# Expert MLP: the first layer computed transposed, with W1 brought tile by tile

## The chip, the cores and the metric

The kernel runs on one core of a Trainium2 chip. The metric is the device time in microseconds of one execution, the median over several runs. The engines of the core are TensorE (PE; its weight loads are listed as PEld), VectorE (DVE), ScalarE (ACT), GpSimd (POOL) and SyncE (SP). Each takes its own instructions in order, and they meet in semaphores. SP computes nothing here: it reads registers, waits, and issues DMAs one after the other.

## The reference

Four layers follow each other on x of 128 x 32 rows of 128 numbers: a conditioned mixture of experts, a rotation, a transformer block with a bias of its own, and a domain adapter. The change concerns the experts of the first layer, all in float32:

```python
h_flat = h.reshape(-1, D)                       # 4096 rows, D = 128
probs = softmax(h_flat @ router_w, axis=-1)     # E = 8 experts
gates, idx = top_k(probs, TOPK)                 # TOPK = 2
gates = gates / gates.sum(-1, keepdims=True)
combine = zeros((N, E)).at[arange(N)[:, None], idx].add(gates)
hid = relu(einsum('nd,edf->nef', h_flat, exp_w1) + exp_b1)   # FF = 512
eout = einsum('nef,efd->ned', hid, exp_w2) + exp_b2
y = einsum('ned,ne->nd', eout, combine)
return x + y.reshape(x.shape)
```

Only the two experts of a row count, so the kernel computes those alone.

## The kernel before

**Three stages.** First the setup and the router: the rows are normalised, the router finds two experts per row, and POOL scatters each row's copies into a list in DRAM, `expert_in_rows`, sorted by expert (line 542). Then the expert stage: `LIST` = 71 tiles of 128 rows, each of one expert, run through that expert's MLP and go out to `expert_out_rows`. Then the rest, from line 582 on, gathers these rows and runs the other layers; the change doesn't touch it.

**SP's order in the setup.** SP issues every load of the program: the small ones (line 384), all experts' W1 in one DMA of 2 MB into the half of the buffer `EXP` that is called `W1E` (line 385), all experts' W2 into the other half (386), the experts' biases `B1E` in 4-byte pieces and `B2E` (389), two stores of zeros (393), the mask (394), and then in a loop 128 bias loads of 64 KB (397). After that it stores zeros behind each expert's rows (403, 404), reads the first four tiles' rows from the list `row_at` (406), waits until the scatters have landed, and loads the first four tiles (422).

**SP's order in the expert stage.** `load(place, d)` reads one number of `row_at` into a register (413), waits until the tile that had the slot four tiles ago was transposed (`e_T`), and issues a 64 KB load into `tile_in` (415). `store(place)` waits for `e_yc` and issues a 64 KB store from `tile_out` (419). After three more loads a loop of 16 turns of four tiles issues `load` for tile n + 7 and `store` for tile n in alternation; seven stores follow.

**The tile pipeline.** `tile_pipeline` calls a function `step` for each engine. A step works on several tiles at once: `ahead` on tile i + 1, `first` on i, `middle` on i - 1, `last` on i - 2. TensorE in a step transposes tile i + 1 (line 1276, into `PS`), transposes the four 128-column pieces of the hidden rows of tile i - 1 (1282), multiplies the transposed hidden pieces of tile i - 2 with W2 (1290, four matmuls, which appear as eight passes), and multiplies tile i + 1 with its expert's W1 (1299, 512 columns, two passes; its result goes to `W0` or `W1`, PSUM banks, printed as W). ScalarE copies the transposed tile to SBUF (719) and takes the ReLU of all 512 columns (723). VectorE copies the first layer's result out of PSUM (1030), adds the bias to the transposed pieces (1036), and adds the second layer's bias into `tile_out` (1044), after waiting until the slot's store of four tiles ago has landed (`tile_st`). `hold(eng, sig, g)` is the wait for signal `sig` of tile g; where the tile number is a register, it costs its engine an instruction (line 324). TensorE gets its experts' numbers from `eight_at`, one number for a turn of four tiles.

Of the kernel before, what the change touches and what calls it, by code (L numbers as in the profile page):

```python
# [14 lines left out]
P = 128  # L15
# [23 lines left out]
def build(nc, a, out):  # L39
# [22 lines left out]
    REGION = B * S + P  # L62
    SPARE = 8
    assert (LIST - 3) % 4 == (LIST - 7) % 4 == 0 and LIST - 2 * NT < SPARE

    wud = nc.dram_tensor("expert_up_rows", [(NX + 1) * A, D], F32, kind="Internal").ap()
    hrows = nc.dram_tensor("expert_in_rows", [NE * REGION + SPARE * P, D], F32, kind="Internal").ap()
    yrows = nc.dram_tensor("expert_out_rows", [LIST * P, D], F32, kind="Internal").ap()

    with ExitStack() as ctx:  # L70
# [14 lines left out]
        W1E = EXP[:, 0:NE * FF].rearrange("p (e f) -> p e f", e=NE)  # L85
# [16 lines left out]
        def part(n):  # L102
# [65 lines left out]
        row_at = sb("row_at", [P, LIST], I32); expert_at = sb("expert_at", [P, LIST], I32); pair_at = sb("pair_at", [P, LIST + 3], I32); eight_at = sb("eight_at", [P, (LIST - 3) // 4], I32)  # L168
# [12 lines left out]
        pairf = hid[:, 0, 1, GN // 2 + P:GN // 2 + P + LIST + 3]  # L181
# [110 lines left out]
        def tile_pipeline(eng, step):  # L292


            step(Place(-1, 1), True, False, False, False)
            step(Place(-1, 2), True, True, False, False)
            step(Place(-1, 3), True, True, True, False)
            with eng.Fori(0, (LIST - 3) // 4) as j:
                for q in range(4):
                    step(Place(j, q), True, True, True, True)  # L300
            j = (LIST - 3) // 4
            step(Place(j, 0), False, True, True, True)
            step(Place(j, 1), False, False, True, True)
            step(Place(j, 2), False, False, False, True)
# [37 lines left out]
        out_view = out.rearrange("(t b) s d -> (b s) t d", b=BT)  # L342
        bias_view = a["fside_Bx16xSxS_0"].rearrange("b h q k -> b q h k")

        @block.sync
        def _(sp):
# [38 lines left out]
            sp.dma_start(W1E[:, :, :], a["L0_cond_exp_w1"].rearrange("e d f -> d e f")).then_inc(ld_exp, 16)  # L385
# [26 lines left out]
            def load(place, d):  # L412
                row = sp.value_load(row_at[0:1, bass.ds(place.at(d), 1)], min_val=0, max_val=NE * REGION + (SPARE - 1) * P)
# [224 lines left out]
        def _(act):  # L638
# [6 lines left out]
            for sig in (a_row, e_in, e_relu):  # L645
# [69 lines left out]
            def step(place, ahead, first, middle, last):  # L715
# [75 lines left out]
        def _(dve):  # L791
# [8 lines left out]
            for sig in (placed, e_hc, e_add, e_yc, r_x, c_sc):  # L800
# [677 lines left out]
```

## Time and profile before

| | us |
|---|---|
| median of 3 runs (724.32 to 731.45) | 728.23 |
| span of the profiled execution | 728.0 |
| router and setup, up to the first tile load's issue | 155.8 |
| expert stage, up to the last tile store's issue | 344.5 |
| the rest | 383.5 |
| TensorE busy in the span | 502.0 (69%) |
| VectorE, ScalarE, GpSimd busy | 422.8, 262.9, 320.9 |

The span runs from the first to the last instruction of one execution, whose own time is one of the three; the median is 0.2 us above the span. The third to fifth lines cut the span at SP's issues in the timeline, and the fifth is the difference to its end. Busy times are unions of instructions; SP has none, since issuing a DMA, reading a register and waiting are not counted as busy. What SP does must be read from its timeline and its waits.

### The profile page before, as it was taken

What the parts mean: (1) busy time and instruction counts of PE and PEld (TensorE: products, weight loads), DVE (VectorE), ACT (ScalarE), POOL (GpSimd) and SP (SyncE); (2) the same over time, 40 slices, a digit from 0 to 9 for tenths busy, and PEclk for the clock granted to TensorE, in tenths of its full rate; (3) what the DMA queues carried; (4) which work ended last, traced back from release to release, by engine and by line L of the source; (5) the groups of instructions that cost most, each with busy time, mean ns of one, the idle gap of its engine ahead of it and who ended that gap; (6) DMA issues with size and microseconds to landing.
All of it is one profiled execution on the core that took longest, in us unless ns stands there. A gap on an engine that the chain in (4) does not pass through costs nothing.

```text
span 728.0 us, 17300 instructions
## 1 busy us (share of the span) xinstructions
PE 502.0 (69%) x5185; PEld 355.6 (49%) x5186; DVE 422.8 (58%) x1252; ACT 262.9 (36%) x454; POOL 320.9 (44%) x433
## 2 busy tenths in 40 slices
PE   0333333029999999998056689787988888888573
PEld 0122222006677677775025557465666656565442
DVE  0588886806666666665246374756586666553502
ACT  0621222003333333332022455563728364655140
POOL 3777767567995000000557181725454463221200
PEclk9999999999999999999558888988979798999775
DMA  5597777633211111111111010000000010000000
GB/s 138 113 254 142 145 134 145 124 105 94 76 54 51 50 53 51 54 50 33 29 30 27 6 31 15 24 12 23 23 23 23 18 28 16 2 16 2 14 1 15
DMA packets 119190, 40.92 MB, mean 56 GB/s; under 512 B 86702, under 2 KB 113186, under 8 KB 119138
## 3 DMA queue, kind: packets, MB, share of 16 engines
q1 hardware_dynamic: 113906, 29.43, 18.4%
q0 software_dynamic: 5232, 10.77, 5.3%
q8 instruction: 36, 0.59, 0.3%
q14 instruction: 16, 0.13, 0.1%
HBM read 27.90 MB, written 12.27 MB: 55 GB/s over the span
## 4 chain that ended last, share of the span: by engine, by line
PE 36%; issue 20%; SPq 16%; POOL 11%; DVE 8%; ACT 6%; DMA 1%; POOLq 1%; DVEq 0%
PE W L1290 10%; PE W L1299 9%; SPq L397 8%; POOL ROOM L582 6%; PE PS L1282 4%; SPq L389 2%; POOL EXP L591 2%; ACT EXP L770 2%; SPq L384 2%; PE PS L1276 2%; SPq L380 2%; PE W L1432 2%; PE W L1433 1%; POOL big L608 1%; DVE st L819 1%
## 5 line engine op out<-in xcount | busy, mean ns | idle before, releaser
L591 POOL TENSOR_TENSOR EXP<-EXP,mx 128x512 f32<-128x512 f32 x32 | 33.6, 1051 | 111.8 <-DVE mx L1089 111.6
L1290 PE MATMUL W<-EXP,hid 128*128 x568 | 78.2, 281 | 1.7 <-ACT hid L723 1.0
L723 ACT ACTIVATE hid<-hid 128x512 f32<-128x512 f32 x71 | 44.7, 630 | 91.0 <-DVE hid L1036 91.0
L1299 PE MATMUL W<-EXP,ROOM 128*128 x142 | 75.7, 616 | 1.3 <-issue 1.3
L542 POOL DMA_INDIRECT expert_in_rows<-ROOM,pos_g x64 | 63.9, 998 | 24.2 <-issue 18.7
L1290 PEld LDWEIGHTS W<-EXP,hid 128*128 128x128 f32 x568 | 68.9, 191 | 9.0 <-issue 8.9
L582 POOL DMA_INDIRECT ROOM<-expert_out_rows,pos_g x64 | 62.8, 981 | 20.1 <-issue 17.4
L1030 DVE COPY hid<-W 128x512 f32<-128x512 f32 x71 | 49.1, 691 | 35.8 <-PE W L1299 33.4
L1036 DVE TENSOR_TENSOR hid<-PS,B1E 128x512 f32<-128x512 f32 x71 | 49.1, 691 | 24.3 <-issue 15.6
L572 POOL COPY EXP<-vm 128x64 f32<-128x64 f32 x2 | 0.4, 230 | 116.0 <-PE W L1290 116.0
L1331 PE MATMUL W<-wv,EXP 128*32 128x128 f32 x1024 | 38.9, 292 | 7.6 <-DVE EXP L1097 7.6
L1086 DVE TENSOR_TENSOR EXP<-PS,BIAS 128x512 f32<-128x512 f32 x32 | 22.0, 688 | 37.8 <-PE PS L1322 37.8
L1282 PE MATMUL PS<-ident_rw,hid 128*128 128x128 f32 x284 | 43.5, 276 | 0.1
L1353 PE MATMUL W<-ROOM,w 128*128 128x512 f32 x64 | 42.8, 807 | 0.9 <-ACT ROOM L755 0.9
L1347 PE MATMUL W<-EXP 128*32 128x36 f32 x1024 | 33.5, 214 | 12.4 <-ACT EXP L734 7.2
L1282 PEld LDWEIGHTS PS<-ident_rw,hid 128*128 128x128 f32 x284 | 32.8, 142 | 17.7 <-issue 15.8
L738 ACT ACTIVATE EXP<-EXP 128x512 f32<-128x512 f32 x32 | 20.1, 629 | 58.2 <-POOL EXP L591 58.1
L1347 PEld LDWEIGHTS W<-EXP 128*32 128x32 f32 x1024 | 30.7, 123 | 18.3 <-ACT EXP L730 8.9
L719 ACT ACTIVATE ROOM<-PS 128x128 f32<-128x128 f32 x71 | 19.7, 277 | 54.7 <-PE PS L1276 53.3
L569 POOL TENSOR_TENSOR BIAS<-BIAS,ot x32 | 39.4, 1262 | 0.0
L1276 PE MATMUL PS<-ident_rw,ROOM 128*128 128x128 f32 x71 | 20.7, 291 | 26.7 <-DMA ROOM<-expert_in_rows 24.9
L633 POOL TENSOR_TENSOR rstd<-ve,half 128x4 f32<-128x4 f32 x8 | 8.5, 1067 | 68.1 <-DVE ve L824 68.1
(276 smaller groups left out, 1089.7 us busy)
## 6 DMA issues: line engine op xcount, KB each, us to landing
BIAS<-fside_Bx16xSxS_dram SPq DMA_DIRECT2D x128, 64.0 KB
ROOM<-expert_in_rows SPq DMA_DIRECT2D x71, 64.0 KB
expert_out_rows<-ROOM SPq DMA_DIRECT2D x71, 64.0 KB, 1.5
EXP<-L_cond_exp_w_dram SPq DMA_DIRECT2D x1, 2048.0 KB, 10.8
out_dram<-ot SPq DMA_DIRECT2D x8, 256.0 KB, 2.3
expert_in_rows<-ROOM,pos_g POOLq DMA_INDIRECT x64
ROOM<-expert_out_rows,pos_g POOLq DMA_INDIRECT x64, 2.6
w<-L_cond_W_dram SPq DMA_DIRECT2D x2, 256.0 KB
```

The source lines that it names most:

```text
L397: sp.dma_start(BIAS[S * b:S * b + S, bass.ds(t, 1), :, :].rearrange("p o h k -> p (o h) k"), bias_view[bass.ds(t * BT + b, 1), :, :, :].re ...
L542: pool.indirect_dma_start(out=hrows[:, :], out_offset=bass.IndirectOffsetOnAxis(ap=pos_g[:, c, k, t:t + 1], axis=0), in_=hrow[:, c, t, 0:D ...
L582: pool.indirect_dma_start(out=Y[:, k, t, :], out_offset=None, in_=yrows[:, :], in_offset=bass.IndirectOffsetOnAxis(ap=pos_g[:, 0, k, t:t + ...
L591: pool.tensor_tensor(Sc[:, c, :, :], Sc[:, c, :, :], bc(mx[:, c, :], S), ALU.subtract).then_inc(c_sub.sem, 1)
L723: act.activation(hd, hd, ACT.Relu).then_inc(e_relu.sem, 1)
L1030: dve.tensor_copy(hid[:, 0, c, :], W[c][:, :]).then_inc(e_hc.sem, 1)
L1036: dve.tensor_tensor(hid[:, 0, 2 + c, :].rearrange("p (c n) -> p c n", c=FC), PS[:, c, :].rearrange("p (c n) -> p c n", c=FC), bc(B1E[:, ba ...
L1282: ins = pe.transpose(PS[:, c, k * P:(k + 1) * P], hid[:, 0, c, k * P:(k + 1) * P], ident[:, :])
L1290: ins = pe.matmul(W[2 + c][:, 0:P], hid[:, 0, 2 + c, k * P:(k + 1) * P], W2E[:, bass.ds(last_expert, 1), k, :].rearrange("p o d -> p (o d) ...
L1299: pe.matmul(W[c][:, :], tile_inT[:, c, :], W1E[:, bass.ds(first_expert, 1), :].rearrange("p o f -> p (o f)"), start=True, stop=True).then_ ...
L1347: ins = pe.matmul(bank(f"C{s}")[S * b:S * b + S, j * GV:(j + 1) * GV], PT[:, j, b * S:b * S + S], VB[:, s % 2, b, j, :], start=True, stop= ...
L1353: pe.matmul(bank(f"F{c}")[:, :], w1[:, c * P:(c + 1) * P], h2T[:, :], start=True, stop=True).then_inc(d_f.sem, 1)
```

## The change

The first layer is computed as its transpose: a 128 x 128 piece of W1 is the stationary operand and the transposed tile moves, four times per tile, so that the hidden rows come out of TensorE already transposed. Two pieces land in a `W` bank and two in a `PS` bank. VectorE adds the bias and takes the maximum with zero on the first two (`e_low`), ScalarE does the ReLU with the bias on the other two (`e_high`). The four transposes, VectorE's copy and its 512-column add are gone, and the pipeline has one step less: `ahead`, `up`, `down`.

W1 is no longer loaded whole. `W1T` has four slots of one expert's W1, and `load` brings 256 KB for each tile, from the expert that follows from the tile's row (`REGION` is now 8192, so the expert is `row // REGION`). This DMA waits until the tile that had the slot was multiplied (`e_h`). TensorE reads only the number of the second layer's expert.

```diff
-        W1E = EXP[:, 0:NE * FF].rearrange("p (e f) -> p e f", e=NE)
+        W1T = EXP[:, 0:4 * FF].rearrange("p (c f) -> p c f", c=4)
...
-            sp.dma_start(W1E[:, :, :], a["L0_cond_exp_w1"].rearrange("e d f -> d e f")).then_inc(ld_exp, 16)
             sp.dma_start(W2E[:, :, :, :], a["L0_cond_exp_w2"].rearrange("e (c p) d -> p e c d", p=P)).then_inc(ld_exp, 16)
...
                 hold(sp, e_T, place.at(d - 4))
                 sp.dma_start(tile_in[:, place.slot(d), :], hrows[bass.ds(row, P), :]).then_inc(tile_ld[place.slot(d)], 16)
+                hold(sp, e_h, place.at(d - 4))
+                sp.dma_start(W1T[:, place.slot(d), :], up_view[bass.ds(row // REGION, 1), :, :].rearrange("o d f -> (o d) f")).then_inc(w1_ld[place.slot(d)], 16)
...
             for c, row in enumerate(first_rows):
                 sp.dma_start(tile_in[:, c, :], hrows[bass.ds(row, P), :]).then_inc(tile_ld[c], 16)
+                sp.dma_start(W1T[:, c, :], up_view[bass.ds(row // REGION, 1), :, :].rearrange("o d f -> (o d) f")).then_inc(w1_ld[c], 16)
```

ScalarE:

```diff
-                if middle:
-                    hold(act, e_add, place.at(-1))
-                    hd = hid[:, 0, 2 + place.slot(-1) % 2, :]
-                    act.activation(hd, hd, ACT.Relu).then_inc(e_relu.sem, 1)
+                if up:
+                    c = place.slot(0)
...
+                    expert = act.value_load(expert_at[0:1, bass.ds(place.at(0), 1)], min_val=0, max_val=NE - 1)
+                    hold(act, e_h, place.at(0))
+                    if not (isinstance(place.j, int) and place.at(0) < 4):
+                        hold(act, e_y, place.at(-4))
+                    act.sem_inc(passed["Activation"])
+                    for k in range(FC // 2, FC):
+                        ins = act.activation(hid[:, 0, c, k * P:(k + 1) * P], PS[:, c % 2, k % 2 * P:(k % 2 + 1) * P], ACT.Relu,
+                                             bias=B1E[:, bass.ds(expert, 1), k:k + 1].rearrange("p o c -> p (o c)"))
+                    ins.then_inc(e_high.sem, 1)
```

VectorE:

```diff
-                    dve.tensor_copy(hid[:, 0, c, :], W[c][:, :]).then_inc(e_hc.sem, 1)
...
-                    dve.tensor_tensor(hid[:, 0, 2 + c, :].rearrange("p (c n) -> p c n", c=FC), PS[:, c, :].rearrange("p (c n) -> p c n", c=FC),
-                                      bc(B1E[:, bass.ds(expert, 1), :].rearrange("p o c -> p (o c)"), P), ALU.add).then_inc(e_add.sem, 1)
...
+                    for k in range(FC // 2):
+                        ins = dve.tensor_scalar(hid[:, 0, c, k * P:(k + 1) * P], W[c % 2][:, k * P:(k + 1) * P],
+                                                B1E[:, bass.ds(expert, 1), k:k + 1].rearrange("p o c -> p (o c)"), 0.0, ALU.add, ALU.max)
+                    ins.then_inc(e_low.sem, 1)
```

TensorE:

```diff
+                if up:
+                    c = place.slot(0)
+                    pe.wait_ge(w1_ld[c], place.round(0) * 16 + 16)
+                    hold(pe, e_in, place.at(0))
+                    hold(pe, e_low, place.at(-2))
+                    hold(pe, e_high, place.at(-2))
                     for k in range(FC):
-                        ins = pe.transpose(PS[:, c, k * P:(k + 1) * P], hid[:, 0, c, k * P:(k + 1) * P], ident[:, :])
-                    ins.then_inc(e_hT.sem, 1)
+                        half_of = (W[c % 2], PS[:, c % 2, :])[k // 2]
+                        ins = pe.matmul(half_of[:, k % 2 * P:(k % 2 + 1) * P], W1T[:, c, k * P:(k + 1) * P], tile_inT[:, c % 2, :], start=True, stop=True)
+                    ins.then_inc(e_h.sem, 1)
...
-                    c = place.slot(1) % 2
-                    hold(pe, e_hc, place.at(-1))
-                    hold(pe, e_in, place.at(1))
-                    pe.sem_inc(passed["PE"])
-                    pe.matmul(W[c][:, :], tile_inT[:, c, :], W1E[:, bass.ds(first_expert, 1), :].rearrange("p o f -> p (o f)"), start=True, stop=True).then_inc(e_h.sem, 1)
```

On SP, in the loop of the expert stage, one tile stands in a row like this before. ISA is a register instruction; a wait in brackets belongs to the instruction that it follows.

```order
L413 ISA
L413 TENSOR_LOAD row_at
L413 ISA x2
L415 ISA [waits e_T]
L415 DMA ROOM<-expert_in_rows 128x128
L324 REGISTER_ALU
L419 ISA [waits e_yc]
L419 DMA expert_out_rows<-ROOM 128x128
```

And like this now:

```order
L413 ISA
L413 TENSOR_LOAD row_at
L413 ISA x2
L415 ISA [waits e_T]
L415 DMA ROOM<-expert_in_rows 128x128
L417 ISA [waits e_h]
L417 DMA EXP<-L_cond_exp_w_dram 128x512
L324 REGISTER_ALU
L421 ISA [waits e_yc]
L421 DMA expert_out_rows<-ROOM 128x128
```

W1's issue, with a register instruction that waits for `e_h`, now stands between the tile's load and the store of the tile seven places earlier; EXP is the buffer of `W1T`.

On TensorE, where one tile's work in the loop meets the next one's, this stands before: the end of a second layer, the first layer, the input's transpose, the hidden rows' transposes, the next second layer.

```order
L1290 ISA
L1290 MATMUL W<-EXP,hid 128x128
L324 REGISTER_ALU [waits e_hc]
L1299 ISA [waits e_in]
L1299 MATMUL W<-EXP,ROOM 128x512
L1276 MATMUL PS<-ident_rw,ROOM 128x128 [waits e_in,tile_ld1]
L1282 MATMUL PS<-ident_rw,hid 128x128 [waits e_hc,e_add]
L1282 MATMUL PS<-ident_rw,hid 128x128 x3
L1290 ISA [waits e_yc,e_relu]
```

And this now:

```order
L1302 ISA
L1302 MATMUL W<-EXP,hid 128x128
L1284 MATMUL PS<-ident_rw,ROOM 128x128 [waits e_in,tile_ld1]
L324 REGISTER_ALU [waits w1_ld0]
L1293 MATMUL W<-ROOM,EXP 128x128 [waits e_high,e_low,e_in]
L1293 MATMUL W<-ROOM,EXP 128x128
L1293 MATMUL PS<-ROOM,EXP 128x128 x2
L1302 ISA [waits e_yc,e_low,e_high]
L1302 MATMUL W<-EXP,hid 128x128
```

The first layer has moved from the step's end to the place of the transposes, in four matmuls with pieces of EXP as weights, behind a wait for its slot's DMA (`w1_ld`), and the second layer waits for both halves of the hidden rows.

## Rows read from the trace of the kernel before

**Rows 1.** Windows, 240 to 340 us: length, busy us (instructions) by engine, clock, DMA.
```profile
240.00:340.00 100.00, 99.07 (x602) 70.91 (x600) 66.94 (x121) 35.78 (x80) 0.00 (x0) 1.00 0.17 50
```

**Rows 2.** Timeline of TensorE over one tile: start us, us, instruction.
```profile
240.14 0.27 PE L1276 MATMUL PS<-ident_rw,ROOM 128*128 128x128 f32 x1
240.25 0.60 PE L1282 MATMUL PS<-ident_rw,hid 128*128 128x128 f32 x4
240.69 1.06 PE L1290 MATMUL W<-EXP,hid 128*128 x8
241.58 1.02 PE L1299 MATMUL W<-EXP,ROOM 128*128 x2
242.44 0.27 PE L1276 MATMUL PS<-ident_rw,ROOM 128*128 128x128 f32 x1
```

**Rows 3.** Timeline of SyncE's queue: two tile loads, four tiles apart.
```profile
229.02 0.34 SPq L415 DMA_DIRECT2D ROOM<-expert_in_rows  x1
239.07 0.34 SPq L415 DMA_DIRECT2D ROOM<-expert_in_rows  x1
```

**Rows 4.** Waits of SyncE, 200 to 326 us: total us, times, longest us.
```profile
SPq L419 <- DVE ROOM L1044: 30.0, 50, 0.7
```

**Rows 5.** Timeline of SyncE's queue, 28 to 52 us.
```profile
29.95 0.43 SPq L385 DMA_DIRECT2D EXP<-L_cond_exp_w_dram  x1
30.59 0.76 SPq L386 DMA_DIRECT2D EXP<-L_cond_exp_w_dram  x1
31.39 12.89 SPq L389 DMA_DIRECT2D B1E<-L_cond_exp_b_dram  x1
44.32 4.30 SPq L389 DMA_DIRECT2D B2E<-L_cond_exp_b_dram  x1
...
50.78 3.98 SPq L397 DMA_DIRECT2D BIAS<-fside_Bx16xSxS_dram  x1
```

**Rows 6.** Timeline, 144 to 158 us: pad stores and the first four tile loads.
```profile
144.96 8.32 SPq L404 DMA_DIRECT2D expert_in_rows<-hBD  x8
...
155.83 1.93 SPq L422 DMA_DIRECT2D ROOM<-expert_in_rows  x4
```

**Rows 7.** Timeline, 136 to 145 us: what else the expert tiles need.
```profile
136.30 1.12 POOL L542 DMA_INDIRECT expert_in_rows<-ROOM,pos_g  x1 [0.30 <-issue]
...
144.39 0.24 DVE L1021 TENSOR_SCALAR widx<-domx,acf 128x32 uint32<-128x32 f32 x1
```

**Rows 8.** Timeline of SyncE's queue at the end of the stage.
```profile
326.84 0.34 SPq L415 DMA_DIRECT2D ROOM<-expert_in_rows  x1
328.02 16.82 SPq L419 DMA_DIRECT2D expert_out_rows<-ROOM  x8
```

**Rows 9.** Groups by line and shape: busy us, mean ns, idle before.
```profile
L1290 PE MATMUL W<-EXP,hid 128*128 x568 | 78.2, 281 | 1.7 <-ACT hid L723 1.0 <-issue 0.6
...
L719 ACT ACTIVATE ROOM<-PS 128x128 f32<-128x128 f32 x71 | 19.7, 277 | 54.7 <-PE PS L1276 53.3
```

**Rows 10.** Timeline, the first layer's first matmul of the stage.
```profile
159.12 2.07 PE L1299 MATMUL W<-EXP,ROOM 128*128 x2 [0.64 <-issue]
```

**Rows 11.** DMA issues: KB each as printed, median us to landing.
```profile
expert_out_rows<-ROOM SPq DMA_DIRECT2D x71, 64.0 KB, 1.5
EXP<-L_cond_exp_w_dram SPq DMA_DIRECT2D x1, 2048.0 KB, 10.8
out_dram<-ot SPq DMA_DIRECT2D x8, 256.0 KB, 2.3
...
X<-x_dram SPq DMA_DIRECT2D x1, 0.5 KB, 9.9
...
EXP<-L_cond_exp_w_dram SPq DMA_DIRECT2D x1, 0.5 KB, 17.8
```

**Rows 12.** Windows of 4 us after the stage (PEclk: granted clock).
```profile
348.00:352.00 4.00, 0.00 (x0) 0.00 (x0) 0.00 (x0) 0.00 (x0) 2.87 (x3) 0.50 0.19 49
...
468.00:472.00 4.00, 2.49 (x42) 1.50 (x42) 2.17 (x5) 3.35 (x7) 3.09 (x4) 1.00 0.19 49
```

More of the change, by code:

```diff
@@ L342, in build @@
         out_view = out.rearrange("(t b) s d -> (b s) t d", b=BT)
+        up_view = a["L0_cond_exp_w1"]
         bias_view = a["fside_Bx16xSxS_0"].rearrange("b h q k -> b q h k")
@@ L643, in step @@
                 ins.then_inc(act_set, 1)
-            for sig in (a_row, e_in, e_relu):
+            for sig in (a_row, e_in, e_high):
                 sig.open(act)
@@ L713, in _, with step @@
             act.activation(g2[:, :], m2[:, :], ACT.Exp).then_inc(gate_act, 1)
-            def step(place, ahead, first, middle, last):
+            def step(place, ahead, up, down):
                 if ahead:
@@ L798, in step @@
                 dve.wait_ge(dve_set, n[0])
-            for sig in (placed, e_hc, e_add, e_yc, r_x, c_sc):
+            for sig in (placed, e_low, e_yc, r_x, c_sc):
                 sig.open(dve)
@@ L962, in _ @@
             then(dve.tensor_scalar(jump[:, :], tiles[:, :], -float(P), float(REGION), ALU.mult, ALU.add))
+            then(dve.tensor_scalar(jump[:, NE - 1:NE], tiles[:, NE - 1:NE], -float(P), float(LAST_REGION), ALU.mult, ALU.add))
             then(dve.tensor_tensor(passed_end, bc(seq[:, :], NE), ends[:, :].unsqueeze(1).broadcast_to([P, LIST, NE]), ALU.is_ge))
@@ L1183, in mark @@
                 assert n[0] == at, (n[0], at)
-            for sig in (a_T, a_rT, e_T, e_h, e_hT, e_y, f_u):
+            for sig in (a_T, a_rT, e_T, e_h, e_y, f_u):
                 sig.open(pe)
@@ L1259, in _, with step @@
             hold(pe, placed, NG - 1, 3)
-            pe.wait_ge(ld_exp, 32)
-            eight = [None]
-            def step(place, ahead, first, middle, last):
+            pe.wait_ge(ld_exp, 16)
+            four = [None]
+            def step(place, ahead, up, down):
                 if isinstance(place.j, int):
-                    two = pe.value_load(pair_at[0:1, place.at(1):place.at(2)], min_val=0, max_val=NE * NE - 1)
+                    expert = pe.value_load(expert_at[0:1, place.at(-1):place.at(0)], min_val=0, max_val=NE - 1) if down else None
                 else:
                     if place.q == 0:
-                        eight[0] = pe.value_load(eight_at[0:1, bass.ds(place.j, 1)], min_val=0, max_val=NE ** 8 - 1)
-                    two = eight[0] // NE ** (2 * place.q) % (NE * NE)
-                first_expert, last_expert = two // NE, two % NE
+                        four[0] = pe.value_load(four_at[0:1, bass.ds(place.j, 1)], min_val=0, max_val=NE ** 4 - 1)
+                    expert = four[0] // NE ** place.q % NE
                 if ahead:
@@ L1288, in step @@
+                if down:
+                    c = place.slot(-1)
+                    hold(pe, e_low, place.at(-1))
+                    hold(pe, e_high, place.at(-1))
+                    hold(pe, e_yc, place.at(-3))
                     pe.sem_inc(passed["PE"])
                     for k in range(FC):
-                        ins = pe.matmul(W[2 + c][:, 0:P], hid[:, 0, 2 + c, k * P:(k + 1) * P], W2E[:, bass.ds(last_expert, 1), k, :].rearrange("p o d -> p (o d)"),
+                        ins = pe.matmul(W[2 + c % 2][:, 0:P], hid[:, 0, c, k * P:(k + 1) * P], W2E[:, bass.ds(expert, 1), k, :].rearrange("p o d -> p (o d)"),
@@ L1291, in step @@
                                         start=(k == 0), stop=(k == FC - 1))
                     ins.then_inc(e_y.sem, 1)
-                if ahead:
-                    c = place.slot(1) % 2
-                    hold(pe, e_hc, place.at(-1))
-                    hold(pe, e_in, place.at(1))
-                    pe.sem_inc(passed["PE"])
-                    pe.matmul(W[c][:, :], tile_inT[:, c, :], W1E[:, bass.ds(first_expert, 1), :].rearrange("p o f -> p (o f)"), start=True, stop=True).then_inc(e_h.sem, 1)
```

80 lines of the change are left out of this document (35 added, 45 removed).

## Prediction, made before the changed kernel ran

> **What bounds the kernel now.** The page's slices show where TensorE is full: the expert stage, roughly 158 to 344 us. I read it first by windows: from 240 to 340 us TensorE is busy 99.07 of 100 us at a granted clock of 1.00, with VectorE at 67 and ScalarE at 36 [rows 1]. One tile in the timeline of TensorE, start to start: input transposed 0.11 us, four transposes of the hidden rows 0.44, eight passes of the second layer 0.89, two passes of the first layer 0.86, together 2.30 [rows 2]; over a loop turn, with its register work, the mean is (239.07 - 229.02) / 4 = 2.51 us [rows 3]. A reader who stops here takes TensorE for the only limit.
>
> The second view is SyncE, which is not in the busy times since it only issues. Its waits give 30.0 us in 50 tiles, 0.60 us per tile, for VectorE's last add [rows 4]; for the tile loads it waits no time that the view lists. So SyncE has work of its own for 2.51 - 0.60 = 1.91 us per tile, for one register read and two DMA issues. The change gives it a third.
>
> The third view is what stands before the stage. The chain of waits lies on SyncE from 31 to 156 us: B1E's issue holds it 12.89 us and B2E's 4.30, and only then come the bias loads from 50.78 on [rows 5], then eight pad stores at a mean pace of (8.32 - 0.33) / 7 = 1.14 us, then the first tile load at 155.83 [rows 6]. What else this load needs was there earlier: the last scatter was issued by 137.4; VectorE's setup ends at 144.6 [rows 7].
>
> **The change, part by part.** The stage counts from the first tile load's issue to the last store's: 155.83 to 328.02 + 16.82 - 0.33 = 344.5 [rows 6, 8], 188.7 us.
>
> TensorE: out go the four transposes (0.44) and the 512-column first layer (0.86); in come four 128-column matmuls in two passes each, the form of the second layer, 0.89 [rows 2, 9]. Net -0.41 us per tile, 2.51 to 2.10, 29 us over 71 tiles if TensorE stayed the limit. The new matmul could differ from its sister only by its operands' places, so 0.86 to 0.97; no gain below that.
>
> SyncE: each tile adds one register instruction with a wait and one issue of W1. No row shows this DMA. Four loads back to back, register work included, take (1.93 - 0.33) / 3 = 0.53 us each [rows 6]; a pad store with its own register read takes 1.14, and bounds it from above. It has no read of its own, so I take 0.55, near the lower row. Below 0.50 I see no reason. SyncE then needs 1.91 + 0.55 = 2.46 us per tile (2.41 to 3.05), more than TensorE's 2.10. **SyncE becomes the limit**, almost at the old pace, and TensorE will stand waiting for W1.
>
> What is still won is the end. Now the last tile load goes out at 326.84 and the last store at 344.5 [rows 8], 17.7 us later, since TensorE is four tiles behind the loads. With SyncE as limit TensorE runs close behind them. Sum of the new stage: eight first issues 8 x 0.53 = 4.2; three loads with register read and W1, 3 x (1.14 + 0.55) = 5.1; 1.0 (0 to 3) for waits on the first tiles, because TensorE starts at half speed (a first layer takes 2.07 us there [rows 10] against 1.02 [rows 2]); 64 turns x 2.46 = 157.4; then, past the last turn's own store, W1's landing 2.3 (256 KB [rows 11]), one up and two downs 3 x 0.89, the add and its hops 0.8, less 0.6 for that store, 5.2. Together 172.9 against 188.7: **-15.8 us**.
>
> A rule of the Trainium skill speaks against bringing W1 in pieces: "DMA: Bandwidth & Descriptors", Rules for kernel authors, wants 1 MiB or more per DMA. By that page's fit of 2.0 us plus bytes at 436 GB/s (Anatomy of one DMA, for GpSimd's path), 256 KB would land in an estimated 2.6 us where the row has 2.3, and my time would be 0.3 us later.
>
> As bandwidth, the new traffic is 384 KB per 2.46 us, 160 GB/s; 2 MB landed in 10.8 us, 194 GB/s [rows 11]. It fits, and four slots give it some 8 us.
>
> Setup: W1's 2 MB load leaves SyncE's queue. It landed 10.8 us after issue, W2's 17.8 [rows 11]; X, as large as W2 and alone on the queue, 9.9. So W1 cost those behind it 17.8 - 9.9 = 7.9 us, or 10.8 - 2.3 = 8.5 by its own landing. B1E's issue stood behind both, so it and everything after it on SyncE moves up by 8.0 (5 to 9.9). Nothing new stands ahead of it, so a loss is excluded. The first tile load moves to 147.8. Next late would be the scatters: 137.4 plus a landing of 1.5 to 2.3, so 8 us of cover are left. VectorE's setup at 144.6, which ScalarE now waits for too, is needed only about 3 us after that load. **-8.0 us**.
>
> ScalarE: out goes one 512-column pass, in come two of about 0.28 (as its 128-column copy [rows 9]) and a register read of about 1.14 - 0.53 = 0.61 [rows 6]. With the copy that is 1.5 us per tile, hidden under 2.46; were the tile period 2.10, it would still be. VectorE trades two 512-column passes for two of 128 columns, and was busy 67 of 100 us before [rows 1]: zero. The list building loses a few small steps off SyncE's path: zero.
>
> A wait is added: W1's issue waits until the matmuls that read its slot are done, and behind it on SyncE stand this turn's store and the next turns' loads. A store that is late keeps VectorE from its add four tiles on, and behind that add wait the next hidden halves. It lands about 0.6 + 1.5 us after W1's issue [rows 11]; the add needs it about when W1 itself has landed and been used, 2.3 + 0.89. One microsecond of cover: zero; without it, about 1 us in each tile.
>
> **Sum.** 728.0 - 15.8 - 8.0 = 704.2 for the profiled span; the median of the runs is 728.23, 0.2 above it, so 704.4. About 1%, 7.3 us, is what a measurement of this kernel can tell from no change.
>
> **The rivals.**
> TensorE stays the limit, if W1's issue overlaps SyncE's other work: 29 us less 2 for the first W1's landing, plus 8.0: 728.2 - 35 = 693. For it: TensorE's 99%. Against: SyncE's issues stand one behind the other in all rows. The Trainium skill's "DMA: Bandwidth & Descriptors", Issuing engines are not separate DMA queues, calls an issue's time "usually small relative to the DMA itself"; by it, this rival would hold. The trace has 0.53 us of issue for 1.5 us of landing, which is not small three times in 2.46 us.
>
> The start doesn't move, because B1E's 4-byte pieces themselves, not W1 before them, hold the issue: 712. Against: B2E's issue too ends only when W2 has landed (30.6 + 17.8 = 48.4 against 44.3 + 4.3 = 48.6 [rows 5, 11]).
>
> W1's issue is dear, say 0.84 us, between the two bounds: 64 x 0.29 = 18.6 more, 723.
>
> The clock falls, and it becomes slower: TensorE idles 0.36 us in each tile, and after idling it had 0.50 granted, 1.2 of 2.4 GHz [rows 12]. At half speed a tile takes 2 x (0.11 + 0.89 + 0.89) = 3.8 us. With half the tiles there the mean is 3.13, 64 x 0.67 = 43 us more: 747. It decides from 28% of the tiles on (0.37 of 1.34). Against: 4 us with TensorE busy 2.49 had the full clock [rows 12], less than the 85% here.
>
> **How the numbers follow.** Forecast 0.55 (698 to 712), TensorE-bound 0.15, no shift 0.10, dear issue 0.11, clock 0.09. Range 690 to 722: it holds the forecast, most of the TensorE case, the unmoved start and the cheaper half of the dear issue, and leaves out the clock. Faster by over 1%, below 721: 0.55 + 0.15 + 0.10 = 0.80. Within 1%: the dear issue and a little of the clock, 0.12. Slower: 0.08.
>
> **What the profile after would show.** SyncE waits for nobody in the loop, tile loads 2.46 us apart; TensorE waits for a DMA into EXP in nearly every tile, its share 80 to 88%; B1E's issue takes about 5 us; first tile load near 148, last store near 321, 6 to 7 us after the last load; clock 1.00 throughout. Wrong would be: SyncE still waiting for VectorE (then TensorE bounds), an issue of W1 well over 0.4 us, or second-layer passes of twice the length.

## The result, and the profile after

The changed kernel takes 716.59 us (median of 4 runs, 713.45 to 718.75), and the kernel before, run beside it, 729.59 (724.32 to 731.45). The medians lie 13.0 us apart; the ratio estimated from all these runs is 0.9847, 95% interval 0.9801 to 0.9893, which is 11.2 us of 729.59. A second measurement later gave 716.03 against 728.70, ratio 0.9828 (0.9799 to 0.9858). Faster by more than 1%, inside the range of 690 to 722, but only about half of the 23.8 us that the sum gave, and 12.2 us above its 704.4.

The profiled execution took 715.17 us, its span is 713.4 against 728.0. Three stretches account for the 14.6 us between the two spans, each of a single execution. To have one end that every kernel shares, I count the stage here to GpSimd's first gather behind it, which follows the landing of the last store (346.95 in the kernel before).

| stretch | before, us | after, us | difference |
|---|---|---|---|
| start of the span to the first tile load | 155.83 | 148.25 | -7.6 |
| first tile load to the first gather | 191.1 | 185.1 | -6.0 |
| first gather to the end | 381.1 | 380.1 | -1.0 |

The first line answers [rows 5, 6]. SyncE's timeline after, a row being start, duration, line, what the DMA moves and how many were issued in a row:

```profile
30.42 0.76 SPq L386 DMA_DIRECT2D EXP<-L_cond_exp_w_dram  x1
31.22 5.22 SPq L389 DMA_DIRECT2D B1E<-L_cond_exp_b_dram  x1
36.48 4.36 SPq L389 DMA_DIRECT2D B2E<-L_cond_exp_b_dram  x1
...
42.96 11.13 SPq L397 DMA_DIRECT2D BIAS<-fside_Bx16xSxS_dram  x11
...
137.17 8.07 SPq L404 DMA_DIRECT2D expert_in_rows<-hBD  x8
148.25 0.36 SPq L424 DMA_DIRECT2D ROOM<-expert_in_rows  x1
148.88 0.34 SPq L425 DMA_DIRECT2D EXP<-L_cond_exp_w_dram  x1
```

B1E's issue took 12.89 us and takes 5.22. The bias loads begin 7.8 us earlier, and 7.6 us of this shift arrive at the first tile load.

In the stage, the windows from 200 to 320 us answer [rows 1]:

```profile
core 0: us, PE busy (x) PEld busy (x) DVE busy (x) ACT busy (x) POOL busy (x), PEclk, DMA share, GB/s
200.00:320.00 120.00, 104.42 (x803) 93.79 (x803) 42.48 (x142) 43.00 (x143) 26.47 (x22) 1.00 0.57 155
```

TensorE fell from 99% to 87% busy at the same full clock: it is no longer the limit. SyncE's timeline shows what is [rows 3]; one iteration of four turns and the first load of the next:

```profile
232.38 0.34 SPq L415 DMA_DIRECT2D ROOM<-expert_in_rows  x1
232.99 0.33 SPq L417 DMA_DIRECT2D EXP<-L_cond_exp_w_dram  x1
233.72 0.35 SPq L421 DMA_DIRECT2D expert_out_rows<-ROOM  x1
234.92 0.35 SPq L415 DMA_DIRECT2D ROOM<-expert_in_rows  x1
235.50 0.33 SPq L417 DMA_DIRECT2D EXP<-L_cond_exp_w_dram  x1
236.12 0.36 SPq L421 DMA_DIRECT2D expert_out_rows<-ROOM  x1
...
242.50 0.34 SPq L415 DMA_DIRECT2D ROOM<-expert_in_rows  x1
```

The four turns take 10.12 us, 2.53 each. SyncE's own waits, from 160 to 325 us, are all in these two rows, where [rows 4] had 30.0 us:

```profile
SPq L421 <- DVE ROOM L1053: 1.2, 1, 1.2
SPq L417 <- PE PS L1293: 0.3, 2, 0.2
```

The first is one store, at 166.25 us, that waits for VectorE's add; after it every turn is SyncE's own work. Over all 64 turns the mean from tile load (L415) to W1 (L417) is 0.583 us, from W1 to the store (L421) 0.625, from the store to the next load 1.343 (a store is followed by the next register read, and in each fourth turn by the loop's return: 1.69 instead of 1.20). Together 2.551 us.

The waits of all engines from 200 to 300 us (total, times, longest) show something that the sum had at nothing:

```profile
ACT hid L734 <- PE PS L1293: 35.2, 40, 1.0
DVE ROOM L1053 <- DMA expert_out_rows<-ROOM: 30.6, 40, 1.2
DVE hid L1044 <- PE W L1302: 30.3, 35, 1.3
...
PE PS L1284 <- DMA ROOM<-expert_in_rows: 3.0, 5, 0.6
```

VectorE stands idle 0.77 us before its last add in every tile, until the store that frees its buffer has landed. The store needs 2.4 us to land where it needed 1.5 [rows 11]:

```profile
expert_out_rows<-ROOM SPq DMA_DIRECT2D x71, 64.0 KB, 2.4
```

A wait of TensorE for W1 isn't listed at all, and one for a tile load in 5 of 40 tiles.

The end of the stage, from the timeline (the store row is all of the last eight):

```profile
321.27 0.33 SPq L417 DMA_DIRECT2D EXP<-L_cond_exp_w_dram  x1
321.80 9.39 SPq L421 DMA_DIRECT2D expert_out_rows<-ROOM  x8
...
324.61 0.29 DVE L1053 TENSOR_TENSOR ROOM<-W,B2E 128x128 f32<-128x128 f32 x1 [0.83 <-DMA expert_out_rows<-ROOM]
325.64 0.68 PE L1293 MATMUL W<-ROOM,EXP 128*128 128x128 f32 x4 [0.36 <-issue]
...
328.19 0.61 DVE L1044 TENSOR_SCALAR hid<-W,B1E 128x128 f32<-128x128 f32 x2 [1.14 <-PE W L1302]
...
329.11 1.15 PE L1302 MATMUL W<-EXP,hid 128*128 x8 [1.38 <-DVE hid L1044]
...
330.54 0.29 DVE L1053 TENSOR_TENSOR ROOM<-W,B2E 128x128 f32<-128x128 f32 x1 [1.04 <-PE W L1302]
```

From the last W1's issue to its tile's up matmuls pass 4.4 us, not the landing's 2.3. In between lies the store issued at 321.80, for which the add at 324.61 waits, and behind that add VectorE's queue of register reads, relus and adds. The last store goes out at 321.80 + 9.39 - 0.35 = 330.84 and the first gather starts at 333.32.

### The profile page after: what moved, and what is told of

Read it like the earlier page. It is cut to its first block, busy times and chain, and to the rows that moved or that the text cites. A ratio compares the mean times of both kernels' runs of the same rounds, so it can differ in the third digit from the quotient of the medians.

```text
span 713.4 us, 18281 instructions
## 1 busy us (share of the span) xinstructions
PE 473.2 (66%) x5327; PEld 367.3 (51%) x5328; DVE 365.4 (51%) x1249; ACT 262.8 (37%) x526; POOL 321.6 (45%) x433
## 4 chain that ended last, share of the span: by engine, by line
PE 27%; SPq 23%; issue 20%; POOL 11%; DVE 8%; ACT 7%; DMA 2%; DVEq 1%; POOLq 0%; ACTq 0%
SPq L397 8%; PE W L1302 5%; POOL ROOM L585 5%; PE W L1293 3%; PE PS L1293 2%; POOL EXP L594 2%; PE W L1358 2%; SPq L385 2%; PE W L1412 2%; PE W L1437 2%; ACT EXP L783 2%; PE W L1438 2%; SPq L413 2%; SPq L417 2%; SPq L421 2%
## 5 line engine op out<-in xcount | busy, mean ns | idle before, releaser
L1302 PE MATMUL W<-EXP,hid 128*128 x568 | 79.7, 283 | 10.2 <-issue 4.7
L1044 DVE TENSOR_SCALAR hid<-W,B1E 128x128 f32<-128x128 f32 x142 | 43.3, 346 | 72.2 <-PE W L1302 46.1
L734 ACT ACTIVATE hid<-PS,B1E 128x128 f32<-128x128 f32 x142 | 44.3, 363 | 65.0 <-PE PS L1293 62.0
L1053 DVE TENSOR_TENSOR ROOM<-W,B2E 128x128 f32<-128x128 f32 x71 | 20.7, 292 | 51.4 <-DMA expert_out_rows<-ROOM 45.4
L1293 PE MATMUL W<-ROOM,EXP 128*128 128x128 f32 x284 | 46.4, 287 | 0.4 <-issue 0.4
L1293 PE MATMUL PS<-ROOM,EXP 128*128 128x128 f32 x284 | 43.8, 277 | 0.0
L1336 PEld LDWEIGHTS W<-wv,EXP 128*32 128x32 f32 x1024 | 29.1, 116 | 22.2 <-DVE EXP L1106 17.5
L1352 PE MATMUL W<-EXP 128*32 128x36 f32 x1024 | 32.0, 210 | 11.8 <-ACT EXP L747 7.2
L1293 PEld LDWEIGHTS W<-ROOM,EXP 128*128 128x128 f32 x284 | 38.0, 194 | 3.6 <-issue 1.8
L1358 PE MATMUL W<-ROOM,w 128*128 128x512 f32 x64 | 39.2, 745 | 0.9 <-ACT ROOM L768 0.9
```

Of the source, the lines that this page charges most:

```text
L734: ins = act.activation(hid[:, 0, c, k * P:(k + 1) * P], PS[:, c % 2, k % 2 * P:(k % 2 + 1) * P], ACT.Relu, bias=B1E[:, bass.ds(expert, 1), ...
L1044: ins = dve.tensor_scalar(hid[:, 0, c, k * P:(k + 1) * P], W[c % 2][:, k * P:(k + 1) * P], B1E[:, bass.ds(expert, 1), k:k + 1].rearrange(" ...
L1293: ins = pe.matmul(half_of[:, k % 2 * P:(k % 2 + 1) * P], W1T[:, c, k * P:(k + 1) * P], tile_inT[:, c % 2, :], start=True, stop=True)
L1302: ins = pe.matmul(W[2 + c % 2][:, 0:P], hid[:, 0, c, k * P:(k + 1) * P], W2E[:, bass.ds(expert, 1), k, :].rearrange("p o d -> p (o d)"), s ...
L1336: ins = pe.matmul(bank(f"V{s}")[S * h:S * h + S, b * D:(b + 1) * D], xmT[:, par, lo:lo + S], wv4[:, h, :, :, :].rearrange("d j h v -> d (j ...
L1352: ins = pe.matmul(bank(f"C{s}")[S * b:S * b + S, j * GV:(j + 1) * GV], PT[:, j, b * S:b * S + S], VB[:, s % 2, b, j, :], start=True, stop= ...
```

## The experiments

My theory after the result: SyncE's issues set the turns, and the miss is W1's issue (0.625, not 0.55) plus a tail lengthened by the stores' landing. Rivals: the stores' landing sets the pace itself, through VectorE; the bytes of W1 do; the earlier start gave all the gain. Each kernel ran beside the kernel before, whose medians in the four later measurements were 728.4, 726.9, 728.7 and 728.3 us. The ratios are estimated from all runs of a measurement and can differ a little from the quotient of the medians. The traces first in one table: first tile load, first gather, the time between, and the mean of 63 turns from the loop's first tile load to its last.

| kernel | first load | first gather | stage, us | turn, us | time, us | ratio (95%) |
|---|---|---|---|---|---|---|
| before | 155.83 | 346.95 | 191.1 | | 728.2 | 1 |
| before, W1 late | 148.62 | 339.61 | 191.0 | | 723.13 | 0.9916 (0.9885 to 0.9946) |
| before, paired stores | 155.66 | 346.49 | 190.8 | | 725.39 | 0.9974 (0.994 to 1.0009) |
| after | 148.25 | 333.32 | 185.1 | 2.55 | 716.59 | 0.9847 (0.9801 to 0.9893) |
| after, again | 147.42 | 332.30 | 184.9 | 2.55 | 716.03 | 0.9828 (0.9799 to 0.9858) |
| after, big W1 load kept | 155.93 | 340.75 | 184.8 | | 722.15 | 0.9907 (0.987 to 0.9944) |
| after, loads cut in two | 147.82 | 391.49 | 243.7 | 3.39 | 771.42 | 1.0595 (1.0541 to 1.065) |
| after, stores earlier | 147.34 | 329.61 | 182.3 | 2.50 | 713.21 | 0.98 (0.976 to 0.9839) |
| after, half of W1 | 148.87 | 331.80 | 182.9 | 2.53 | 713.78 | 0.9814 (0.9771 to 0.9856) |
| after, W1 four times only | 147.79 | 318.79 | 171.0 | | 699.08 | 0.9628 (0.9584 to 0.9673) |
| after, ScalarE stores | 148.28 | 326.05 | 177.8 | 2.37 | 706.81 | 0.9709 (0.9658 to 0.976) |
| the same, behind relu | 147.93 | 320.20 | 172.3 | 2.27 | 701.08 | 0.9651 (0.9605 to 0.9697) |
| the same, eight tiles a loop | 147.69 | 320.23 | 172.5 | 2.31 | 701.55 | 0.9624 (0.9588 to 0.9661) |
| after, paired stores | 147.81 | 318.58 | 170.8 | 2.27 | 700.62 | 0.9614 (0.9579 to 0.965) |

### The two halves of the gain, apart

In the kernel before, the 2 MB load of W1 moves behind the bias loads; nothing else changes.

```diff
-sp.dma_start(W1E[:, :, :], a["L0_cond_exp_w1"].rearrange("e d f -> d e f")).then_inc(ld_exp, 16)
 sp.dma_start(W2E[:, :, :, :], a["L0_cond_exp_w2"].rearrange("e (c p) d -> p e c d", p=P)).then_inc(ld_exp, 16)
...
+sp.dma_start(W1E[:, :, :], a["L0_cond_exp_w1"].rearrange("e d f -> d e f")).then_inc(ld_exp, 16)
 sp.wait_ge(pads_ready, 1)
```

> The kernel before with nothing changed but the place of W1's 2 MB load: it stands behind the 128 bias loads instead of ahead of W2's. Theory (W1's bytes held B1E's issue and so all of SyncE's later issues): B1E's issue takes 5 us instead of 12.9, the first tile load goes out at about 148 instead of 155.8, the rest is as before: 722 us against 729.6. Rival (B1E's own 4-byte pieces hold the issue): first tile load at 155.8, 729.6 us.

In the changed kernel the 2 MB load is put back where it was, unused, and is waited for.

```diff
+sp.dma_start(EXP[:, 0:NE * FF].rearrange("p (e f) -> p e f", e=NE), a["L0_cond_exp_w1"].rearrange("e d f -> d e f")).then_inc(ld_exp, 16)
 sp.dma_start(W2E[:, :, :, :], a["L0_cond_exp_w2"].rearrange("e (c p) d -> p e c d", p=P)).then_inc(ld_exp, 16)
...
+sp.wait_ge(ld_exp, 32)
...
-pe.wait_ge(ld_exp, 16)
+pe.wait_ge(ld_exp, 32)
```

> The changed kernel with the whole 2 MB load of W1 left at its old place, its data unused. Theory: B1E's issue takes 12.9 us again, the first tile load goes out at about 155.8 instead of 148.3, the expert stage keeps its 182.6 us: 724 us against 716.6. Rival (the earlier start is not due to W1's load): 717 us.

723.13 and 722.15 us, both as the theory had it. The table shows the parts apart: the late load moves the first tile load to 148.62 and leaves the stage at 191.0; the kept load leaves the first tile load at 155.93 and the stage at 184.8. The ratios multiply to 0.9824, and the whole change measured 0.9847 and 0.9828. Both halves are real, and they add. That the load is what held B1E's issue is shown too: it takes 5.26 us with W1 late, 12.20 with it kept. Of the 7.3 us by which the late load moves the first gather, the medians show 5.3; the stretch behind the stage was 0.8 us longer in that trace, and the rest is less than the runs scatter.

### One more issue on SyncE

Each tile load, the first four too, is cut into two DMAs of 64 rows, and TensorE waits for both; bytes and order stay.

```diff
-sp.dma_start(tile_in[:, place.slot(d), :], hrows[bass.ds(row, P), :]).then_inc(tile_ld[place.slot(d)], 16)
+sp.dma_start(tile_in[0:P // 2, place.slot(d), :], hrows[bass.ds(row, P // 2), :]).then_inc(tile_ld[place.slot(d)], 16)
+sp.dma_start(tile_in[P // 2:P, place.slot(d), :], hrows[bass.ds(row + P // 2, P // 2), :]).then_inc(tile_ld[place.slot(d)], 16)
```

> The changed kernel with each tile's 64 KB load cut into two of 64 rows: one more issue on SyncE per tile, the same bytes, no further wait. Theory (SyncE's issues set the pace of the expert stage): tile loads go from 2.53 to about 3.07 us apart, the stage grows by 64 x 0.54 = 35 us, 751 us in all against 716.6. Rival A (the store's landing, for which VectorE's last add waits, sets the pace): 2.53 stays, 717 us. Rival B (the DMA engines' traffic sets it): 2.53 stays, 717 us.

771.42 us, in the theory's direction and 20 us beyond its figure. SyncE's timeline, one turn:

```profile
236.10 0.50 SPq L415 DMA_DIRECT2D ROOM<-expert_in_rows  x1
236.80 0.47 SPq L416 DMA_DIRECT2D ROOM<-expert_in_rows  x1
237.49 0.40 SPq L418 DMA_DIRECT2D EXP<-L_cond_exp_w_dram  x1
238.17 0.36 SPq L422 DMA_DIRECT2D expert_out_rows<-ROOM  x1
239.39 0.50 SPq L415 DMA_DIRECT2D ROOM<-expert_in_rows  x1
```

The two halves take 0.70 and 0.69 us, each more than the whole load's 0.58, and W1's part is longer too, so a turn has some 0.8 us more (3.39 in the mean, against 2.55). Over 71 tiles that is the 58.6 us by which the stage grew. A DMA more, with not one byte more, is paid in full: SyncE is the limit. TensorE's granted clock was 1.00 here too, from 240 to 300 us, with 40.65 of the 60 us busy.

### Stores from ScalarE

The stores leave SyncE's queue; ScalarE's step issues the store of the tile two before, ahead of its relu.

```diff
 def step(place, ahead, up, down):
+    if not isinstance(place.j, int) or place.at(-2) >= 0:
+        store(place, -2)
     if up:
...
 load(Place(j, q + 1), 4)
-store(Place(j, q - 2))
```

> The changed kernel with the tile stores issued by ScalarE instead of SyncE, each two tiles after its add. Theory: SyncE's turn falls from 2.53 to about 1.9 us, TensorE with 2.10 becomes the limit, the stage shrinks by 64 x 0.43 = 27 us: 690 us against 716.6. Rival A (store landing): the add still waits for a store that takes 2.4 us to land, though it is issued sooner; the pace changes by at most 0.1 us, 710 to 717 us. Rival B (traffic): pace unchanged, 717 us.

706.81 us, between the two. SyncE's turn fell only to 2.37 us, and now it waits for the up matmuls, from 200 to 300 us:

```profile
SPq L417 <- PE PS L1293: 18.9, 21, 1.4
```

ScalarE's timeline shows one thing that may keep TensorE from its own pace:

```profile
245.15 0.63 ACT L733 ACTIVATE hid<-PS,B1E 128x128 f32<-128x128 f32 x2 [1.26 <-PE PS L1293]
245.67 0.28 ACT L719 ACTIVATE ROOM<-PS 128x128 f32<-128x128 f32 x1
246.67 0.34 ACTq L713 DMA_DIRECT2D expert_out_rows<-ROOM  x1
247.87 0.63 ACT L733 ACTIVATE hid<-PS,B1E 128x128 f32<-128x128 f32 x2 [1.93 <-PE W L1302]
```

The store at 246.67 goes out 0.72 us after the copy ahead of it, 0.16 after the end of VectorE's add of 246.22 to 246.51, and the relu behind it can only come after it. So the store goes behind the relu:

```diff
 def step(place, ahead, up, down):
-    if not isinstance(place.j, int) or place.at(-2) >= 0:
-        store(place, -2)
     if up:
...
         ins.then_inc(e_high.sem, 1)
+    if not isinstance(place.j, int) or place.at(-2) >= 0:
+        store(place, -2)
```

> The stores are on ScalarE's queue as in the run of 706.8 us, but behind the bias and relu of the turn and not ahead of them, so that ScalarE no longer holds relu back while it waits for VectorE's add of two tiles before. Theory (that wait at the loop's return, 0.7 us in every fourth turn, and what follows from it, makes up most of 2.38 against 2.10 us a tile): turns of 2.15 to 2.25 us, 695 to 699 us. Rival (TensorE's own return of the loop, or SyncE's wait for the buffers, holds 2.38 us): 705 to 708 us.

701.08 us, again between: 2.27 us a turn, somewhat over half of the way from 2.37 to the middle of the 2.15 to 2.25 expected, and 5.5 us less in the stage. Holding relu back behind the store was a good part of what was left, and not all.

### Stores two turns earlier

SyncE issues the store of tile n + 2 where it issued that of tile n: two stores go out ahead of the loop and two fewer behind it, and the count of instructions stays.

```diff
+for i in range(2):
+    store(Place(0, i - 2))
 with sp.Fori(0, (LIST - 7) // 4) as j:
     for q in range(4):
         load(Place(j, q + 1), 4)
-        store(Place(j, q - 2))
+        store(Place(j, q))
```

> SyncE issues the store of each tile two turns earlier, so that it has landed well before VectorE's add four tiles later needs its buffer; number and kind of SyncE's instructions per turn stay. Theory (SyncE's own issue time sets the loop; VectorE's wait for the store's landing only lets the tiles run later behind their loads, which is paid once, at the end): the turns stay at 2.53 us, the time from the last W1 issue to the first gather falls by about 2 us, total about 714.5 us beside 716.6 for the kernel after. Rival (the store's landing of 2.4 us sets the pace through VectorE): with that wait gone the turns fall to 2.1 to 2.3 us, total 700 to 705 us. A second rival (the store's transfer is not waited for in any way that counts): 716.6 us.

713.21 us. VectorE's wait for the store is gone from the list (what it waits for before its adds now are matmuls, 18.3 us before 37 adds, so that even there 0.49 us are idle before each), and the turn went from 2.55 only to 2.50: the landing does not set the pace. The stage is 2.6 to 2.8 us shorter, 1.5 of it after the last W1 (7.8 us to the last add at 326.83, where it was 9.3). That rests on the traces alone: the ratio of this run doesn't part from the two of the changed kernel (0.98 against 0.9847 and 0.9828).

### W1 without its bytes, and without its issue

From the fifth tile on only half of W1's columns are loaded:

```diff
-sp.dma_start(W1T[:, place.slot(d), :], up_view[bass.ds(row // REGION, 1), :, :].rearrange("o d f -> (o d) f")).then_inc(w1_ld[place.slot(d)], 16)
+sp.dma_start(W1T[:, place.slot(d), 0:FF // 2], up_view[bass.ds(row // REGION, 1), :, 0:FF // 2].rearrange("o d f -> (o d) f")).then_inc(w1_ld[place.slot(d)], 16)
```

> Leaves out part of the work: from the fifth tile on only 256 of W1's 512 columns are loaded per tile, the other half of the buffer is stale. The issues stay, the bytes of the W1 transfer halve. Theory (SyncE's issue sets the pace, bytes are hidden): turns of 2.53 us, 716 us, at most 1 us less from the end. Rival (bytes count, by the queue behind which the stores land, 2.4 us instead of the 1.5 us before): landing near 1.9 us, turns of 2.3 us, total 702 to 706 us.

The turn is 2.53 us and W1's share of it, to the store, 0.625 as before: the bytes don't set the pace. The stage lost 2.1 us, more than the one allowed, about half of it in one early turn: a store issue of 1.71 us at 166.25 in the changed kernel, 0.67 here, since its wait for VectorE's add fell from 1.2 to 0.4 us. What the bytes do lengthen is the store's landing: from 200 to 300 us the add that waits for a store begins 2.67 us after that store's issue in the changed kernel (median of 40) and 2.04 us after it here.

The other half of that question takes the issue away as well:

```diff
-hold(sp, e_h, place.at(d - 4))
-sp.dma_start(W1T[:, place.slot(d), :], up_view[bass.ds(row // REGION, 1), :, :].rearrange("o d f -> (o d) f")).then_inc(w1_ld[place.slot(d)], 16)
...
-pe.wait_ge(w1_ld[c], place.round(0) * 16 + 16)
+pe.wait_ge(w1_ld[c], 16)
```

> Leaves out part of the work: after the first four tiles no W1 is loaded, and the later tiles use the first four tiles' W1 (wrong weights). It prices all that the repeated W1 loads cost. Theory (each costs SyncE 0.62 us per turn, and below that the loop meets the limit that the kernel with stores on ScalarE showed, 2.38 us a tile): turns of 2.3 to 2.4 us, 64 x 0.15 to 0.23 plus some 4 us of the fill and tail, 698 to 704 us. Rival (TensorE's 2.10 us is the next limit): 64 x 0.43, 686 to 689 us. Rival (the loads are hidden, the loop has another limit): 716 us.

699.08 us: 14.1 us less in the stage, as the theory said. Half of the bytes was worth 2.1 of them; the issue, with the other half, 11.9.

### Fewer issues, same bytes, in both kernels

On top of the earlier stores, two tiles go out in one DMA of 128 KB, every second turn.

```diff
-def store(place):
-    hold(sp, e_yc, place.at(0))
-    sp.dma_start(yrows[bass.ds(place.at(0) * P, P), :], tile_out[:, place.slot(0), :]).then_inc(tile_st[place.slot(0)], 16)
+def store(place, n=2):
+    c = place.slot(0)
+    hold(sp, e_yc, place.at(n - 1))
+    sp.dma_start(yrows[bass.ds(place.at(0) * P, n * P), :].rearrange("(t p) d -> p t d", p=P), tile_out[:, c:c + n, :]).then_inc(tile_st[c // 2], 16)
...
-        store(Place(j, q))
+        if q % 2:
+            store(Place(j, q - 1))
```

> As the run with earlier stores (713.2 us), but SyncE stores two tiles with one DMA of 128 KB, every second turn: same bytes, half as many store issues. Theory (issues on SyncE set the pace; one costs some 0.6 us): 0.3 us less a turn, 2.2 us, or the 2.28 to 2.31 us at which the loop met its next limit; 64 x 0.2 to 0.3 = 13 to 19 us less, 694 to 700 us. Rival (bytes or the landing of the stores set it): no faster than 713 us.

700.62 us, 2.27 us a turn, within a microsecond of the theory's range. The store now stands in every second turn only:

```profile
237.35 0.34 SPq L415 DMA_DIRECT2D ROOM<-expert_in_rows  x1
237.93 0.33 SPq L417 DMA_DIRECT2D EXP<-L_cond_exp_w_dram  x1
238.47 0.41 SPq L422 DMA_DIRECT2D expert_out_rows<-ROOM  x1
239.71 0.34 SPq L415 DMA_DIRECT2D ROOM<-expert_in_rows  x1
240.29 0.33 SPq L417 DMA_DIRECT2D EXP<-L_cond_exp_w_dram  x1
241.47 0.33 SPq L415 DMA_DIRECT2D ROOM<-expert_in_rows  x1
```

2.36 us from load to load with a store, 1.76 without; the loop's return makes the mean longer. In the kernel before, the same pairing (of tiles n - 1 and n) should do nothing, if TensorE was the limit there:

```diff
-store(Place(j, q - 2))
+if q % 2:
+    store(Place(j, q - 3))
```

> The kernel before with the same pairing of stores: one DMA of 128 KB every second turn, after the second tile's add (not earlier than before). Theory (in the kernel before TensorE sets the turns, 2.51 us, and SyncE waits 0.6 us a turn; only the change made SyncE the limit): SyncE waits longer, no gain, 727 to 730 us. Rival (fewer issues on SyncE help either kernel): 64 x 0.2 to 0.3 less, 709 to 715 us.

725.39 us, a little below the theory's range, and no difference that the interval parts from none. From 240 to 340 us TensorE is 98.92 us busy, and SyncE waits more for VectorE's add:

```profile
SPq L420 <- DVE ROOM L1046: 36.6, 20, 4.5
```

That is 0.92 us a tile where it was 0.60 [rows 4]. The pair of runs shows that the change moved the limit from TensorE to SyncE.

### What is left at 2.27 us

Four versions end at 2.27 to 2.31 us a turn, or a stage of 171 to 173 us, none at TensorE's 2.10, and not all for one reason. With the stores in pairs SyncE still waits for almost nothing, from 200 to 300 us:

```profile
SPq L422 <- DVE ROOM L1056: 0.7, 3, 0.3
```

There its own work still sets the turns. In the other three it waits 16 to 21 of these 100 us, so something else does. One attempt at the cause writes every loop of the version with stores behind relu out for eight tiles (the four left over follow behind the loop):

```diff
-with eng.Fori(0, (LIST - 3) // 4) as j:
-    for q in range(4):
-        step(Place(j, q), True, True, True)
+with eng.Fori(0, (LIST - 3) // 8) as i:
+    for q in range(8):
+        step(Place(i * 2 + q // 4, q % 4), True, True, True)
```

> The run with the stores behind relu on ScalarE's queue (701.1 us, 2.31 us a tile, TensorE 92% busy) with every engine's loop written out for eight tiles instead of four, so that the return of the loop comes half as often. Theory (what is left between 2.31 and TensorE's own 2.10 us a tile is the return, some 0.8 us each time): 2.2 us a tile, 693 to 696 us. Rival (it lies in the waits between the engines within a tile): 700 to 702 us.

701.55 us, 2.31 a turn: the loop's return is not what is left. TensorE is 94% busy there, and what its remaining idle time waits for was not settled. A rival that no run tested is VectorE. In the version with stores behind relu its queue shows:

```profile
243.40 0.61 DVE L1044 TENSOR_SCALAR hid<-W,B1E 128x128 f32<-128x128 f32 x2 [0.77 <-PE W L1302]
244.44 0.29 DVE L1053 TENSOR_TENSOR ROOM<-W,B2E 128x128 f32<-128x128 f32 x1 [0.42 <-issue]
245.49 0.61 DVE L1044 TENSOR_SCALAR hid<-W,B1E 128x128 f32<-128x128 f32 x2 [0.77 <-issue]
246.64 0.29 DVE L1053 TENSOR_TENSOR ROOM<-W,B2E 128x128 f32<-128x128 f32 x1 [0.54 <-issue]
247.69 0.61 DVE L1044 TENSOR_SCALAR hid<-W,B1E 128x128 f32<-128x128 f32 x2 [0.76 <-PE W L1302]
```

From relu to relu pass 2.09 and 2.20 us, and over half of its idle time from 200 to 300 us stands as "issue": the profile shows nothing that it waits for there. In the code it reads the tile's expert number into a register before each of the two.

The changed kernel itself was measured once more beside these runs, as a base for the small gains:

> The changed kernel itself beside the others of this call, so that differences of 2 to 4 us from it can be read on one chip. Theory: 716 us, 3 us above the run with earlier stores; rival (that gain was the chip's): 713 us.

716.03 us, stage 184.9: the theory's figure.

## Why the prediction was right in sign and too large

The median lies 4.6 us above the 698 to 712 that the forecast gave its own case; inside the range of 690 to 722 it falls by the room that was left there for the rivals.

**Setup, right.** -8.0 forecast, -7.6 seen, and the mechanism, B1E's issue behind the 2 MB, is shown from both sides. The rival of an unmoved start falls.

**SyncE becomes the limit, right.** So are TensorE's 87%, inside the 80 to 88 named, and the clock, 1.00 throughout the stage; the rival of a falling clock falls with it, and the run with cut loads had 1.00 with TensorE 68% busy. The rival in which TensorE stays the limit falls by the paired stores.

**The sum of the stage, wrong by 9.7 us.** By the forecast's own count, to the last store's issue, the stage takes 330.84 - 148.25 = 182.6 us, not 172.9. Term by term:

- Fill: 10.3 forecast; measured to the end of the third fill load's W1 issue, at 158.86, 10.6. +0.3.
- The 64 turns, 157.4; measured to 322.16, 163.3. +5.9. The step that failed is "I take 0.55, near the lower row": W1's issue takes 0.625 in the mean of the loop, 64 x 0.075 = 4.8; the rest is the one wait of 1.2 us at 166.25, and without it SyncE's other work is the 1.91 forecast. The 0.53 came from straight-line issues [rows 6], and there it held (148.88 to 149.41 after); in the loop W1's part is 0.53 in some turns, 0.61 and 0.73 in others, 0.73 being the first turn after the return. A row from straight-line code was taken for the loop; what makes the turns differ is not shown.
- The tail, 5.2; measured 330.84 - 322.16, 8.7. +3.5. It was built as W1's landing and three steps of TensorE, and that path is the second step that failed: the last tiles don't wait for W1. They wait for VectorE, whose adds stand behind the landing of a store, which is worth 1.5 us (the run with earlier stores). The rest was not tested; by the timeline the last down matmuls wait 1.38 us for VectorE's relu.

**"One microsecond of cover: zero" failed.** The store was to land 0.6 + 1.5 us after W1's issue. Issued behind W1's 256 KB it lands in 2.4 us, the cover is gone, and VectorE's add waits for it in every tile. The price I set for that, "about 1 us in each tile", was wrong as well: with SyncE as limit the wait mostly lets all engines run later behind the loads. Removing it is worth 2.6 to 2.8 us of the whole stage, not 71.

**TensorE waiting for W1 in nearly every tile, wrong.** It runs so late behind the loads that W1 has landed. With earlier stores, where it runs closer behind them, it waits for tile loads (8.7 us in 23 tiles, from 200 to 300 us) and still never for W1: it transposes tile i + 1 ahead of multiplying tile i, and that tile's load is issued after tile i's W1.

**From span to time, 1.6 us too little.** The forecast put the time 0.2 us above the span. In the executions measured with their spans the time is about 1.8 us above it (715.17 against 713.4), so the 704.2 of the span stood for 706.0, and the span of 728.0 before belongs to an execution of about 729.8 us, none of the three listed there.

**W1's issue is dear** was the rival nearest in mechanism to what came, priced at 0.84; the truth lay a quarter of the way there. TensorE's 2.10, on which the TensorE rival stood, and its 693 were not reached by any kernel run here.

The Trainium skill ("DMA: Bandwidth & Descriptors", Issuing engines are not separate DMA queues) has it that issuing from several engines only saves the sequencer's time for it, usually small against the DMA itself. The first half holds here: moving the stores to ScalarE bought 10 to 15 us. The second doesn't: an issue cost 0.53 to 0.73 us beside 2.4 of landing, three stood in each turn of 2.55, and they set the pace of the stage. The Trainium skill's rule against cutting a transfer into two partition halves ("DMA: Bandwidth & Descriptors", Rules for kernel authors) agrees with the run with cut loads, 0.83 us a tile more.

Of the versions that do the whole work the fastest are 701.08 with the stores on ScalarE behind relu (701.55 with eight tiles a loop) and 700.62 with the stores earlier and in pairs on SyncE: 12.8 and 14.3 us less in the stage than the changed kernel (of 185.1).

## What to carry to other kernels

An engine that only issues has a pace like any other: count its DMAs per tile, each by a row from inside a loop like the one you will run, and treat a third issue per tile as you would a third matmul. When the limit moves to the issuing engine, merging two DMAs into one, or moving one to another engine's queue behind the work that is waited for there, can give back more than fewer bytes do (here 11.5 us of the stage for the pairs beyond the earlier stores, and 12.8 for the move, against 2.1 for half of W1's bytes). Where such an engine sets the pace, a wait of another engine inside a turn need not be paid per tile: here VectorE's, in all 71 tiles, cost under 3 us, half of it at the end. Look for it in the tail.

## What the runs showed of the hardware that was not expected

A DMA of 64 rows of 512 bytes took longer to issue than one of 128 (0.47 to 0.54 us against 0.33 to 0.36), in every turn of the run with cut loads; nothing here says why. On SyncE, a turn that begins with the loop's return costs twice: 0.49 us more ahead of the load (1.69 against 1.20), and W1's part 0.73 instead of 0.53 to 0.61. And 2 MB more in flight on the queue made the issue of B1E's 4-byte pieces behind it about 7 us longer (11.9 to 12.9 us in the three kernels with both 2 MB loads ahead of it, 5.1 to 5.4 us in the eleven with one).
